# Window attention over 32 images: the outer loop of every engine's program takes four images a turn

### What is the reference?

```python
x = x + _L0_conv_ref(_gn(x), qkv_w, qkv_b, proj_w, proj_b, bias_table)
x = x + _L1_conv_ref(_gn(x), kernel, alpha, bias)

# _L0_conv_ref, for windows xw of the rolled image
qkv = (xw @ qkv_w + qkv_b).reshape(BnW, N, 3, nh, hd).transpose(2, 0, 3, 1, 4)
q, k, v = (qkv[0] * scale, qkv[1], qkv[2])
attn = jnp.einsum('bhnd,bhmd->bhnm', q, k)
...
attn = jax.nn.softmax(attn, axis=-1)
out = jnp.einsum('bhnm,bhmd->bhnd', attn, v).transpose(0, 2, 1, 3).reshape(BnW, N, C)
out = out @ proj_w + proj_b

# _L1_conv_ref
gate = conv * alpha[0, 0] + bias[0, 0]
return gate * x + x
```

### Which lines change?

In the programs of all engines, the outer loop over images 1 to 29 becomes a loop of 7 turns with four images in each, emitted one after another, and image 29 follows as code of its own. `walk` serves GpSimd, ScalarE, VectorE and TensorE; the second place is SyncE's program. The steps, their order and the semaphores are as they were, and so is the convolution.

```diff
+IMAGES_A_TURN = 4
+IMAGE_TURNS = (NI - 3) // IMAGES_A_TURN
...
                 image(0, False, True, True)
-                with eng.Fori(1, NI - 2) as n:
+                with eng.Fori(0, IMAGE_TURNS) as k:
+                    for i in range(IMAGES_A_TURN):
+                        image(IMAGES_A_TURN * k + i + 1, True, True, True)
+                for n in range(IMAGES_A_TURN * IMAGE_TURNS + 1, NI - 2):
                     image(n, True, True, True)
                 image(NI - 2, True, True, False)
                 image(NI - 1, True, False, False)
...
                 image(0, False, True, True)
-                with sp.Fori(1, NI - 2) as n:
+                with sp.Fori(0, IMAGE_TURNS) as k:
+                    for i in range(IMAGES_A_TURN):
+                        image(IMAGES_A_TURN * k + i + 1, True, True, True)
+                for n in range(IMAGES_A_TURN * IMAGE_TURNS + 1, NI - 2):
                     image(n, True, True, True)
                 image(NI - 2, True, True, False)
                 image(NI - 1, True, False, False)
```

### What does the profiler show before the change?

How to read it: one execution, slowest core, us unless ns; L and a number is a source line. 1 busy time by engine, 2 the same in 40 slices (tenths; PEclk the granted TensorE clock), 3 DMA queues, 4 the chain that set the end, 5 groups by cost and what they waited for, 6 DMA issues and landing times. The chain is left out here.

```text
span 8718.5 us, 343377 instructions
## 1 busy us (share of the span) xinstructions
PE 7835.1 (90%) x115691; PEld 6526.6 (75%) x115691; DVE 6170.4 (71%) x11808; ACT 5828.4 (67%) x10835; POOL 5255.3 (60%) x4155
## 2 busy tenths in 40 slices
PE   7999999999999999999999999999997677777776
PEld 5877777777777777777777777777786566676665
DVE  6888887887888888788778787788886344444443
ACT  5666666666666666666666666666665777787776
POOL 4666666666666666666666666666665444555444
PEclk9999999999999999999999999999998888988888
DMA  4322222222222222222222222223233788888887
GB/s 124 82 77 77 77 78 74 76 77 76 76 77 78 77 77 77 74 78 76 76 74 77 75 78 75 76 74 78 77 78 96 164 186 178 182 179 183 183 187 152
DMA packets 1097641, 879.52 MB, mean 101 GB/s; under 512 B 958885, under 2 KB 981976, under 8 KB 1091844
## 3 DMA queue, kind: packets, MB, share of 16 engines
q1 hardware_dynamic: 1092868, 850.63, 40.6%
q0 software_dynamic: 3584, 13.69, 0.4%
HBM read 509.56 MB, written 355.49 MB: 99 GB/s over the span
## 5 line engine op out<-in xcount | busy, mean ns | idle before, releaser
L548 ACT ACTIVATE k_sb<-psum,b_keys 32x392 f32<-32x392 f32 x2048 | 1144.3, 581 | 1176.9 <-PE psum L936 1125.7
L1281 PE MATMUL psum<-z,band 128*64 128x112 f32 x24576 | 1409.9, 272 | 562.6 <-ACT z L1258 433.3
L1281 PEld LDWEIGHTS psum<-z,band 128*64 128x64 f32 x24576 | 1274.8, 144 | 697.6 <-ACT z L1258 561.0
L1258 ACT ACTIVATE z<-y_img,rows 128x116 f32<-128x116 f32 x3072 | 1483.1, 581 | 432.5 <-DMA y_img<-y_patch 328.0
L488 POOL TENSOR_TENSOR y_dev<-y_strip,pivot_row 112x672 f32<-112x672 f32 x480 | 772.8, 1610 | 1449.9 <-DVE y_strip L785 1449.9
L1290 POOL TENSOR_TENSOR y_img<-gated_z,y_img 128x464 f32<-128x464 f32 x512 | 954.4, 1888 | 1006.2 <-DVE gated_z L1311 1006.1
L456 POOL TENSOR_TENSOR t_sb<-t_sb,mx 113x441 f32<-113x441 f32 (+1 forms) x1536 | 1256.5, 844 | 344.9 <-DVE mx L754 344.8
L936 PE MATMUL psum<-k_sb,q_sb 96*49 96x147 f32 x16384 | 1360.6, 298 | 2.7 <-issue 2.0
L1311 DVE SCALAR_TENSOR_TENSOR gated_z<-psum,small,z 128x464 f32<-128x464 f32 x768 | 538.4, 701 | 1126.2 <-PE psum L1281 1124.9
L936 PEld LDWEIGHTS psum<-k_sb,q_sb 96*49 96x49 f32 x16384 | 992.7, 127 | 305.6 <-issue 294.6
L746 DVE TENSOR_TENSOR t_sb<-psum,bias_sb 113x441 f32<-113x441 f32 (+1 forms) x1536 | 855.8, 557 | 231.8 <-PE psum L936 230.1
(11 more groups left out here) (94 smaller groups left out, 12577.8 us busy)
## 6 DMA issues: line engine op xcount, KB each, us to landing
y_img<-y_patch SPq DMA_DIRECT2D x128, 1392.0 KB, 22.4
out<-y_img SPq DMA_DIRECT2D x512, 294.0 KB
xres<-in_x SPq DMA_DIRECT2D x485, 252.0 KB
xin<-in_x SPq DMA_DIRECT2D x470, 252.0 KB
y_patch<-y_strip SPq DMA_DIRECT2D x1152, 70.9 KB
y_patch<-y_strip SPq DMA_DIRECT2D x384, 73.5 KB
y_patch<-y_strip SPq DMA_DIRECT2D x288, 60.8 KB
xres<-in_x SPq DMA_DIRECT2D x485, 34.1 KB
```

The costliest lines, as they stand in the source:

```text
L548: nc.scalar.activation(dst, src, ACT.Identity, bias=shift).then_inc(k_evac[h][i], 1)
L1258: zz = nc.scalar.activation(z[g % 3][:, i, :], img[:, c, :], ACT.Identity, bias=rows[u][:, 2, c:c + 1], scale=rows[u][:, 1, c:c + 1])
L1281: mm = nc.tensor.matmul(conv_bank(g)[rows_, BLK * i + b0:BLK * i + b0 + OUTB], band[:, block, CG * g + i, rows_], z[g % 3][:, i, NWB * blo ...
```

### How fast was the old version?

| | before |
|---|---|
| median of three runs | 8734.3 us (8708.98 to 8743.65) |
| the profiled execution | 8720.33 us, its span 8718.5 us |
| TensorE busy, of the span | 7835.1 us, 90% |
| VectorE, ScalarE, GpSimd busy | 71%, 67%, 60% |
| TensorE busy from 2000 to 2216 us, in the attention | 209.66 of 216.00 us |
| granted TensorE clock in that stretch | 0.95 |

### Did it help?

Change in run time: -0.85%.

The changed kernel takes 8642.46 us (median of 7 runs, 8619.81 to 8663.57), the kernel before beside it 8705.6 us (7 runs); the ratio is 0.9915, 95% interval 0.989 to 0.9941. By the ratio, at 8705.6 us, that is 74 us less, with an interval of 51 to 96 us; the two medians themselves lie 63 us apart. The profiled execution has a span of 8655.8 us against 8718.5 us.

What follows compares the result with a forecast made beforehand. TensorE was taken to bound the attention, busy 209.66 of 216 us. Removing 22 jumps at 4.15 us, 91 us, from 8734 us gave 8643 us, taken as 8640 us, with 8 chances in 10 for 8600 to 8700 us.

Steps and rivals of the forecast that it cites:

- TensorE's stop at the start of an image: At an image's first transposes: about 2.6 us with no releaser but "issue", put down to the outer loop's jump back.
- the target has to be fetched anew: At the outer loop's jump back: every engine at once must fetch the jump's target anew, which stops TensorE about 2.6 us.
- The strongest rival: Image's head: register-number work recurs, longer expressions add some 0.5 us to each of 28 images; near 8750 us; no own chance.
- That all engines pay the jump together: At the jump back: all engines fetch at once; TensorE waits 2.74 us itself, 0.82 us more for late-restarting ScalarE.
- The sum, 22 jumps at 4.15 us: Outer loop: 28 jumps back become 6, so 22 go at about 4.15 us each, 91 us in all.
- The price: Between images: 15.85 us across a jump against 11.70 us from image 29 to 30, so about 4.15 us a jump.
- slow matmuls follow some of the stops: Passages between images: some may give more than 4.15 us, as TensorE's granted clock averages 0.95 there; no size given.
- The wait for xin is inside the image and stays: Inside each image: TensorE's stop of about 3 us for the strip xin remains after the change.

### Why was the prediction right?

**The main cause: 22 jumps back of the outer loop are gone, on all engines at once.** The prediction took TensorE's stop at the start of an image, a wait with no releaser, for the jump back of the outer loop, and the trace of the change bears this out: the stop fell from 27 times (71.4 us) to 6 times (15.1 us), one for each jump left, and with fourteen images a turn to one time (3.2 us) and 8616.83 us. The passage from one image to the next, from the values of an image's last step to those of the next one's first, takes 11.69 us wherever no jump lies in it, and 18.27 us on average at the six jumps left. The prediction said that the target has to be fetched anew; the instruction queues moved 13 packets in one passage with a jump and 2 in one without, which fits, though no run separates the fetch from the jump.

**The strongest rival failed.** It had the stop as work at an image's head that the register-held image number brings, and so a time near 8750 us. Passages inside a turn have the number in a register and take the same 11.69 us as the passage between images that are written out.

**That all engines pay the jump together was right, and is what makes the change worth its time.** With four a turn in TensorE's program alone the ratio to before is 1.0025 (1.0006 to 1.0044): its own stop was replaced by a wait for ScalarE's normalised columns (61.8 us, 22 times). With four a turn everywhere but there the ratio is 0.9976 (0.9952 to 1.0), and TensorE's stop stayed (77.1 us, 27 times). Together they give 0.9915. The stops overlap in time, so neither half of the change shortens the passages: 29 of them took 471.9 us before, 489.4 and 474.9 us with one half, and 378.6 us with both.

**The sum, 22 jumps at 4.15 us, was right at the passages, with some luck.** The price was the difference of two passages, one across a jump (15.85 us) and one where the loop is left (11.70 us). The passages fell by 93 us, from 471.9 to 378.6 us, where 91 us were forecast. The luck is that two errors cancel: the 28 passages with a jump took 16.44 us on average before, 4.75 us over 11.69 us, as slow matmuls follow some of the stops (the prediction had allowed for that, without a price), so 22 of them would be 104 us; but the six left are dearer than that, at 18.27 us. By the timed runs the whole gained 74 us (51 to 96 us; 63 us by the medians), where the forecast of 8640 us from 8734 us meant 94 us; 91 us lies inside that interval, so the times alone don't show the sum as too large. The time itself, 8642.46 us, came so near because the kernel before, too, was faster in the runs beside it (8705.6 us).

**What the sum left out is the clock.** "The wait for xin is inside the image and stays" is true of the wait, a stop of TensorE in an image's 15th step for the load of an input strip (106.8 us, then 103.1 us), but not of the time around it. In the profiled executions the last two steps of the images, which hold that stop, took 927.6 us before and 968.8 us after, since TensorE's clock was granted at half (1.2 in place of 2.4 GHz) for 273 us of them in place of 184 us. TensorE's idle time over 29 images fell by 68 us, 3.1 us for each jump gone, and its busy time rose by 14 us.

**How firm that is.** The half clock is different from run to run: the seven runs of the changed kernel lie between 8619.81 us at a mean granted clock of 0.938 and 8663.57 us at 0.933, the profiled one is the second slowest of them, and with fourteen a turn the same two steps took 932 us. So the 41 us may belong to that execution and not to the change. What stands clear of the noise in the timed runs is that the worth of the jumps depends on the other stop. With the stop for xin taken out of both kernels (an early transpose reads a constant instead of the strip), one image a turn takes 8654.87 us and four a turn 8500.94 us: 154 us for the same 22 jumps. In their profiled executions TensorE's idle time over the 29 images differs by 69 us, as with the stop, and its busy time by 103 us with the same matmuls; together 172 us. So the idle time removed is the same with and without the stop for xin, and the clock makes the difference. These are single executions: with fourteen a turn, the stop for xin in place, idle time was 92 us less than before and busy time 31 us less. The time at half clock differs by 222 us, from 594 us to 372 us, and half of it, 111 us, would be its cost. The factor one half is also what the Trainium skill takes ("TensorE: Matmul & The Clock Gate", section "Terms": the penalty is about the throttled time by one minus the clock's share), and the 103 us measured are near it. Why the clock fell less often with both stops gone, and why the slow clock that was left lay in the last step of the image, wasn't settled.

### What carries over to other kernels?

Here a stop with no releaser that came on TensorE, VectorE and ScalarE at nearly the same moment, once in each turn of a long loop, was the jump back. Look for that sign, price the jump by comparing the passage with one that runs straight, and take the jump out of every program that feeds the bounding engine, since one program alone gained nothing here. Count the idle time removed as the sure part (68 and 69 us here, 3.1 us a jump) and the clock as an uncertain one: in the profiled executions it took 14 us back with four images a turn and gave 31 us with fourteen while another stop of 3 us an image stayed, and with four a turn it gave 103 us once that one was gone too.

### What did the hardware show that was not expected?

The clock also fell where TensorE was never idle. In the second step of an image it runs the sums over the strips, matmuls of two columns; the time line of the kernel after, and the stretches of that step and of the one behind it:

```profile
3819.48 2.46 PE L1031 MATMUL psum<-mean_col,y_acc 112*96 112x2 f32 x28
3821.88 1.53 PE L960 MATMUL psum<-w_qkv,xn 96*49 96x96 f32 x32
...
3823.98 2.50 PE L1022 MATMUL psum<-w_proj,oT 97*64 97x96 f32 x28
```

```profile
3807.88:3821.88 14.00, 14.00 (x205) 12.00 (x204) 10.87 (x22) 10.59 (x21) 9.59 (x10) 1.00 0.28 74
3821.88:3838.28 16.40, 16.40 (x176) 13.34 (x175) 10.47 (x24) 6.29 (x11) 4.53 (x4) 0.69 0.29 80
```

TensorE counts as busy for all of the 14.00 us, and hadn't stopped in the passage before it either, yet soon after these sums the clock is granted at half (mean 0.69 in the next stretch), and 28 matmuls of the projection take 2.50 us in place of 1.37 us. The clock was at half for part of that stretch in 22 of 29 images before the change and in 25 after, and in this image that made it 16.40 us in place of 11.69 us. That the narrow sums bring the fall is not shown: no run left them out.
